# Two-layer decoder on 8 cores: channel attention with the scores made a second time, channels on the partitions, instead of turned probabilities

## What was changed

Channel attention: the scores are made as before, but only for their largest. One row of each head's keys that was zero is set to 1 (`lift`), so that this row of the queries is added to every score of that query. The negated largest are written as columns of a zeroed tile (`toplift`), turned, and added to the queries (`lower`, into `xnj`); a second product, with the key channels on the partitions, then gives scores that are already lowered by their largest. ScalarE takes the exponential of both chunks in one instruction, straight into `xpT`. The sums come from a second product beside the values, with ones (`onez`), and VectorE divides at the end. Rounding and clipping of the quantised weights go to GpSimd, the search for the largest weight to the end of the first stage. Sparse FFN: gate and up products are made in halves, the comparisons are counted by TensorE in bf16 (`wins`), and `add_residual` stands ahead of the norm. `w0k` is loaded ahead of `ident`, and three numbers of `keep_warm` matmuls are lower.

```diff
@@ constants
-WARM_A0, WARM_C0, WARM_F0, WARM_A1, WARM_A2, WARM_M0 = 10, 2, 3, 3, 6, 12
-WARM_STEP, WARM_Q, WARM_ON, WARM_EXP = 1, 3, 8, 4
-WARM_BREAK = 4
+WARM_A0, WARM_C0, WARM_F0, WARM_A1, WARM_A2, WARM_M0 = 10, 2, 1, 0, 6, 12
+WARM_STEP, WARM_Q, WARM_ON, WARM_EXP = 1, 3, 8, 3
...
+    lift = np.zeros((P, XJ), np.float32)
+    for j in range(XJ):
+        lift[[lift_row(j, r) for r in range(R)], j] = 1.0
     feature = np.arange(MC * P) // EI
     return {
         "c_ident": np.eye(P, dtype=np.float32),
         "c_rope": np.ascontiguousarray(rope).astype(np.float32),
...
+        "c_cols": np.concatenate([parity, turn, lift], 1).astype(np.float32),
@@ load_all
     load(k.x[:, :], "x", "x")
+    load(k.w0k[:, :, :], "w0k", "w0k")
     load(k.ident[:, :], "c_ident", "ident")
-    load(k.w0k[:, :, :], "w0k", "w0k")
     load(k.rope[:, :, :], "c_rope", "rope")
     load(k.w0q[:, :, :], "w0q", "w0q")
@@ self_attention, vector
                     dve.wait_ge(k_rotated, 1)
+            dve.wait_ge(i["ctx"], LOADS["ctx"])
+            mask_biases(k, dve)
         else:
...
-            dve.wait_ge(i["ctx"], LOADS["ctx"])
-            mask_biases(k, dve)
+            largest_weights(k, dve)
     return Stage(gpsimd=gpsimd, tensor=tensor, scalar=scalar, vector=vector)
@@ prepare_values
-    pool.wait_ge(k.blank, 1)
+    pool.wait_ge(k.loaded["bf"], LOADS["bf"])
+    nc.gpsimd.tensor_scalar(k.minusb[:, :], k.identb, -1.0, None, ALU.mult)
+    nc.gpsimd.memset(k.toplift[:, :, :, :], 0.0)
+    nc.gpsimd.memset(k.onez[:, :, :], 0.0).then_inc(k.blank, 1)
+    pool.wait_ge(k.blank, 2)
+    for j in range(XJ):
+        nc.gpsimd.memset(k.onez[:, j, XD * j:XD * j + XD], 1.0)
     pool.wait_ge(k.ctxT_ready, 1)
     for kc in range(KC):
         for j in range(XJ):
@@ spread_keys
     for j in range(XJ):
-        ins = k.nc.scalar.activation(k.keys[:, j, :], k.ctx[:, :], ACT.Copy, scale=k.mine[:, j:j + 1])
+        ins = k.nc.scalar.activation(k.keys[:, j, :], k.ctx[:, :], ACT.Identity, bias=k.lift[:, j:j + 1], scale=k.mine[:, j:j + 1])
     ins.then_inc(k.keys_ready, 1)
@@ channel_attention
     norm = Norm(k, "c0")
...
+    names = "q_ready s_done max_ready max_turned lowered t_done exp_done pv_done"
+    q_ready, s_done, max_ready, max_turned, lowered, t_done, exp_done, pv_done = (k.sem("c0_" + n) for n in names.split())
+    def bank(b):
+        return k.psum[:, b, :].rearrange("p (c n) -> p c n", c=KC)
+    S = [[bank(b) for b in by_turn] for by_turn in ((0, 1, 2, 3), (4, 5, 6, 0), (5, 6, 0, 1), (6, 0, 1, 2))]
+    T = [[bank(b) for b in by_turn] for by_turn in ((1, 2, 3, 4), (2, 3, 4, 5), (3, 4, 5, 6), (0, 3, 1, 2))]
+    NUM, SUM = k.psum[:, 7, 0:D], k.psum[:, 7, D:2 * D]
     CV = NUM
...
+    LAST = XJ - 1
+    ALL, LOW, HIGH = slice(0, P), slice(0, P // 2), slice(P // 2, P)
+    def scores_of(n, qc):
+        return S[1][0][:, 1, :] if (n, qc) == (0, 1) else S[n // R][n % R][:, qc, :]
+    def largest_of(heads):
+        return heads + 1
     def gpsimd(pool):
         norm.gpsimd(pool)
+        round_weights(k, pool)
+        scale_diagonals(k, pool)
     def tensor(pe):
...
+        def scores(j, qc):
+            for r in range(R):
+                rows = slice(32 * r, 32 * r + 32)
+                last = nc.tensor.matmul(scores_of(R * j + r, qc), k.xn[rows, qc * P:(qc + 1) * P], k.keys[rows, j, :], start=True, stop=True)
+                if qc == KC - 1 or (j, r) == (0, 0):
+                    last.then_inc(s_done, 1)
+        def turn_largest(j, rows, out):
             for qc in range(KC):
...
+                last = nc.tensor.transpose(out[rows, 0, qc * P:(qc + 1) * P], k.toplift[:, j, qc, rows], k.ident[:, :])
+            last.then_inc(max_turned, 1)
+        def lowered_scores(j, tiles):
+            for lc in range(KC):
+                for r in tiles:
                     rows = slice(32 * r, 32 * r + 32)
...
+                    last = nc.tensor.matmul(T[j][r][:, lc, :], k.keys[rows, j, lc * P:(lc + 1) * P], k.xnj[rows, j % 2, :], start=True, stop=True)
+                    if lc == KC - 1:
+                        last.then_inc(t_done, 1)
+        def values(j, tiles):
+            for out, w in ((NUM, None), (SUM, k.onez)):
                 for lc in range(KC):
...
+                    for r in tiles:
+                        by = k.vz[:, lc, R * r + j, :] if w is None else w[:, j, :]
+                        last = nc.tensor.matmul(out[32 * r:32 * r + 32, :], by, k.xpT[:, j % 2, r, lc, :], start=w is None and j == 0 and lc == 0,
+                                                stop=j == LAST and lc == KC - 1, skip_group_check=True)
+            last.then_inc(pv_done, 1)
         context_values_product(k, pe, CV)
         keep_warm(k, pe, WARM_C0, bank=5)
         pe.wait_ge(k.keys_ready, 1)
+        pe.wait_ge(q_ready, 1)
         scores(0, 0)
+        pe.wait_ge(q_ready, 2)
         scores(0, 1)
         norm.wait_stored(pe)
...
+        pe.wait_ge(max_ready, largest_of(1))
+        for qc in range(KC):
+            scores(1, qc)
         pe.wait_ge(k.ctx_operands, 1)
...
+        keep_warm(k, pe, WARM_EXP, bank=7)
+        pe.wait_ge(max_ready, largest_of(R))
+        turn_largest(0, ALL, T[0][0])
+        pe.wait_ge(lowered, 1)
+        pe.wait_ge(max_ready, largest_of(R + 1))
+        lowered_scores(0, range(R))
+        pe.wait_ge(k.values_ready, 1)
+        for j in range(1, LAST):
+            pe.wait_ge(max_ready, largest_of(R * (j + 1)))
+            pe.wait_ge(exp_done, R * (j - 1) + 1)
+            scores(j + 1, 0)
+            pe.wait_ge(exp_done, R * (j - 1) + 2)
+            turn_largest(j, ALL, T[j][0])
+            scores(j + 1, 1)
+            pe.wait_ge(exp_done, R * j)
+            if j == 1:
+                values(j - 1, range(R))
+            pe.wait_ge(lowered, j + 1)
+            pe.wait_ge(max_ready, largest_of(R * (j + 1) + 1))
+            lowered_scores(j, range(R))
+            if j > 1:
+                values(j - 1, range(R))
+        pe.wait_ge(max_ready, largest_of(R * LAST + 2))
+        turn_largest(LAST, LOW, T[LAST][0])
+        pe.wait_ge(lowered, LAST + 1)
+        pe.wait_ge(exp_done, R * (LAST - 1) + 1)
+        lowered_scores(LAST, (0, 1))
+        pe.wait_ge(max_ready, largest_of(XP))
+        turn_largest(LAST, ALL, T[LAST][2])
+        pe.wait_ge(lowered, LAST + 2)
+        lowered_scores(LAST, (2, 3))
+        pe.wait_ge(exp_done, R * LAST)
+        values(LAST - 1, range(R))
+        pe.wait_ge(exp_done, R * LAST + 2)
+        values(LAST, (0, 1))
+        pe.wait_ge(exp_done, XP)
+        values(LAST, (2, 3))
     def scalar(act):
         norm.store_x(act)
         context_values(k, act, CV)
...
         for n in range(XP):
...
+            j, r = n // R, n % R
+            act.wait_ge(t_done, n + 1)
+            if j >= 2:
+                act.wait_ge(pv_done, j - 1)
+            nc.scalar.activation(k.xpT[:, j % 2, r, :, :], T[j][r], ACT.Exp).then_inc(exp_done, 1)
         nc.scalar.activation(k.warm[:, :], k.zero[:, :], ACT.Silu)
     def vector(dve):
...
+        def largest(n):
+            j, r = n // R, n % R
+            column = lift_row(j, r)
+            for qcs in ((0, 1), (1, 2)) if n == 0 else ((0, 2),):
+                qcs = slice(*qcs)
+                dve.wait_ge(s_done, qcs.stop if n == 0 else n + 2)
+                src = scores_of(0, qcs.start).unsqueeze(1) if n == 0 else S[j][r]
+                nc.vector.tensor_reduce(k.toplift[:, j, qcs, column:column + 1], src, AX.X, ALU.max, negate=True).then_inc(max_ready, 1)
+        def lower(j, rows, out, n):
+            dve.wait_ge(max_turned, n)
+            if j >= 2:
+                dve.wait_ge(t_done, R * (j - 1))
+            nc.vector.tensor_tensor(k.xnj[rows, j % 2, :], k.xn[rows, :], out[rows, 0, :], ALU.add).then_inc(lowered, 1)
         norm.moments(dve)
         step = k.step
...
             nc.vector.tensor_scalar(chunk, chunk, k.rstd[:, :], None, ALU.mult).then_inc(q_ready, 1)
-        largest_weights(k, dve, 0)
...
+        scale_weights(k, dve)
+        dve.wait_ge(k.blank, 2)
+        for r in range(R):
+            largest(r)
+        largest(R)
+        lower(0, ALL, T[0][0], 1)
+        for j in range(1, LAST):
+            for r in range(1, R):
+                largest(R * j + r)
+            lower(j, ALL, T[j][0], j + 1)
+            largest(R * (j + 1))
+        largest(R * LAST + 1)
+        largest(R * LAST + 2)
+        lower(LAST, LOW, T[LAST][0], LAST + 1)
+        largest(R * LAST + 3)
+        lower(LAST, HIGH, T[LAST][2], LAST + 2)
+        dve.wait_ge(pv_done, XJ + 1)
+        step(nc.vector.reciprocal(k.xgain[:, :], SUM))
+        step(nc.vector.scalar_tensor_tensor(k.xgain[:, :], NUM, k.biascol[:, 8:9], k.xgain[:, :], ALU.mult, ALU.mult))
         norm.wait_stored(dve)
         nc.vector.tensor_tensor(k.x[:, :], k.x[:, :], k.xgain[:, :], ALU.add).then_inc(k.x_ready, 1)
@@ sparse_ffn
+    WINS = [k.psum[:, b, :].rearrange("p (i n) -> p i n", n=P) for b in (0, 2)]
```

(151 more changed lines are left out.)

86 lines of the change are left out of this document (7 added, 79 removed).

## The program it belongs to

```python
x = x + _L0_attn_ref(_layernorm(x), ...)
x = x + _L0_xattn_ref(_layernorm(x), ctx_2048, ctx_2048, gamma)   # channel attention
x = x + _L0_ffn_ref(_layernorm(x), w_gate, w_up, w_down)          # sparse FFN
...
def _L0_xattn_ref(q, k, v, gamma):       # q, k, v: (16, 64, 256); 8 heads of 8 rows each
    qh = q.reshape(B, h, dq, Lq); kh = k.reshape(B, h, dq, Lk); vh = v.reshape(B, h, dv, Lk)
    qk = einsum('bhdq,bhdl->bhql', qh, kh) * scale      # 256 x 256 per head
    sm = softmax(qk, axis=-1)
    return gamma * einsum('bhql,bhdl->bhdq', sm, vh).reshape(B, Dv, Lq)

def _L0_ffn_ref(x, w_gate, w_up, w_down):
    h = silu(x @ w_gate) * (x @ w_up)                   # 1024 wide
    # of every 4 neighbours in h the 2 of largest magnitude are kept, the others set to 0
    return sparsify_2to4(h) @ w_down
```

## The kernel as it stood

| | |
|---|---|
| median of 3 timed runs | 120.16 us (120.05 to 124.65) |
| profiled execution, its own time | 119.65 us |
| its span (slowest of 8 cores; all 117.3 to 117.7) | 117.7 us |
| busy share: TensorE / VectorE / ScalarE / GpSimd | 88% / 61% / 45% / 7% |
| granted TensorE clock in all 40 slices of the span | 9 tenths or more of full speed |
| chain that ended last, by engine | PE 56%, issue 16%, DVE 16%, DMA 4%, ACT 4% |
| exponentials of channel attention (L829), 128x256, x32 | 475 ns each, and 205 ns for each reading of its sum |

### One profiled run, no edit

How to read it: one execution, slowest core, us unless ns; L and a number is a source line. 1 busy time by engine, 2 the same in 40 slices (tenths; PEclk the granted TensorE clock), 3 DMA queues, 4 the chain that set the end, 5 groups by cost and what they waited for, 6 DMA issues and landing times.

```text
span 117.7 us, 2220 instructions; the slowest of 8 cores (117.3 to 117.7 us)
## 1 busy us (share of the span) xinstructions
PE 103.8 (88%) x835; PEld 71.7 (61%) x835; DVE 72.2 (61%) x220; ACT 52.5 (45%) x155; POOL 8.2 (7%) x24
## 2 busy tenths in 40 slices
PE   7767999879799999799769898998897999999991
PEld 2245566356466647499547664763473488999780
DVE  5535776798999995407984347496876758023501
ACT  5204747596887968736602557212341152221000
POOL 3200311000000000900001000010000100000000
PEclk9999999999999999999999999999999999999999
DMA  4799999999999820000000000000000000000001
GB/s 72 135 277 266 303 320 328 340 372 336 349 333 328 322 92 0 6 0 0 0 0 0 0 6 0 0 0 0 8 0 0 0 6 0 0 0 0 0 0 45
DMA packets 4507, 12.49 MB, mean 106 GB/s; under 512 B 1409, under 2 KB 2401, under 8 KB 3730
## 3 DMA queue, kind: packets, MB, share of 16 engines
q1 hardware_dynamic: 4498, 12.37, 34.1%
HBM read 12.23 MB, written 0.13 MB: 105 GB/s over the span
## 4 chain that ended last, share of the span: by engine, by line
PE 56%; issue 16%; DVE 16%; DMA 4%; ACT 4%; POOL 1%; SPq 1%; POOLq 1%; DVEq 0%
PE psum L1292 10%; PE psum L944 6%; PE psum L769 5%; PE psum L1314 5%; PE psum L781 4%; DMA w0k<-w0k_dram 4%; PE psum L789 3%; ACT xprob L829 3%; PE psum L385 2%; DVE negmax L872 2%; DVE rowmax L430 2%; PE psum L573 2%; PE psum L373 2%; PE psum L283 2%; PE psum L520 2%
## 5 line engine op out<-in xcount | busy, mean ns | idle before, releaser
L283 PE MATMUL psum<-one 128*128 128x512 bf16 x76 | 20.8, 402 | 0.9 <-POOL one L479 0.9
L829 ACT ACTIVATE xprob<-psum,negmax 128x256 f32<-128x256 f32 x32 | 14.8, 475 | 3.9 <-DVE negmax L872 3.9
L283 PEld LDWEIGHTS psum<-one 128*128 128x128 bf16 x76 | 7.5, 104 | 8.6 <-issue 2.5
L872 DVE TENSOR_REDUCE negmax<-psum 128x2 f32<-128x512 f32 x16 | 10.7, 686 | 1.9 <-PE psum L769 1.9
L781 PE MATMUL psum<-ident,xprob 128*128 128x128 f32 x64 | 9.3, 281 | 2.3 <-ACT xprob L829 1.4
L781 PEld LDWEIGHTS psum<-ident,xprob 128*128 128x128 f32 x64 | 6.8, 140 | 6.2 <-ACT xprob L829 4.1
L769 PE MATMUL psum<-keys,xn 32*128 32x256 f32 x64 | 8.0, 400 | 0.0
L858 DVE COPY xpT<-psum 128x512 f32<-128x512 f32 x11 | 7.4, 683 | 0.1
L430 DVE TENSOR_REDUCE rowmax<-psum 128x4 f32<-128x256 f32 x12 | 4.8, 418 | 4.3 <-PE psum L365 4.3
L232 POOL TENSOR_TENSOR rstd<-moments,minushalf 128x1 f32<-128x1 f32 x5 | 2.9, 571 | 62.3 <-DVE moments L206 62.3
L1292 PE MATMUL psum<-xnT,wmg 128*128 128x128 f32 (+1 forms) x52 | 6.7, 280 | 0.0
(11 more groups left out here) (210 smaller groups left out, 180.3 us busy)
## 6 DMA issues: line engine op xcount, KB each, us to landing
wmg<-wmg_dram SPq DMA_DIRECT2D x1, 1632.0 KB, 11.1
wmu<-wmu_dram SPq DMA_DIRECT2D x1, 1632.0 KB, 16.4
wmd<-wmd_dram SPq DMA_DIRECT2D x1, 1536.0 KB, 18.5
wgate<-wgate_dram SPq DMA_DIRECT2D x1, 1024.0 KB, 9.8
wup<-wup_dram SPq DMA_DIRECT2D x1, 1024.0 KB, 12.6
wdown<-wdown_dram SPq DMA_DIRECT2D x1, 1024.0 KB, 15.9
raw<-raw_dram SPq DMA_DIRECT2D x1, 512.0 KB, 6.3
w1qk<-w1qk_dram SPq DMA_DIRECT2D x1, 512.0 KB, 14.8
```

The lines of the kernel that those rows point to most:

```text
L283: k.nc.tensor.matmul(k.psum[:, bank, :], k.one[:, :].broadcast_to([P, P]), k.one[:, :].broadcast_to([P, 512]), start=True, stop=True)
L829: last = nc.scalar.activation(k.xprob[:, n % 4, qc, :], SB[:, n % R, qc, :], ACT.Exp, bias=k.negmax[:, n, qc:qc + 1], accum_out=k.xsum[:, ...
L872: nc.vector.tensor_reduce(k.negmax[:, n, :], SB[:, n % R, :, :], AX.X, ALU.max, negate=True).then_inc(max_ready, 1)
```

## Expected

The prediction took TensorE to bound channel attention. It summed 120.16 + 1.0 (stage) - 0.85 (FFN) - 0.75 (warming matmuls) - 0.3 (earlier `w0k`) = 119.3 us, range 116.8 to 121.8.

## Measured

The edit cost 2.7% of the run time.

The changed kernel takes 123.31 us (median; 120.10 before): 2.7% slower, ratio 1.027 with an interval of 1.023 to 1.031. I had said 119.3 us, at most 121.8. (On the chip of the last two experiments neighbouring pairs of cores, in the kernel before as well, at times ran with a mean clock of 0.97 or less; there I compare the runs without such pairs.)

A forecast was written before the change was run, and what follows sets the result against it.

The forecast's parts named there:

- TensorE bounds channel attention: Channel attention: the chain of waits runs through TensorE's transposes, scores and values, 5.3 us a turn before the change.
- a middle turn: Channel attention: 1.1 + 1.1 for scores, 0.25 for two transposes, 2.3 for values, 4.75 us of TensorE work.
- 0.5 us of waiting: Channel attention: the loop through three engines leaves TensorE waiting about 0.5 us a turn.
- FFN, norm and load order: Outside channel attention: FFN -0.85 us, three warming matmuls on the path -0.75, earlier `w0k` -0.3.
- the term of +1 us for the stage: Channel attention: the stage ends 1 us later than before, range 0 to 2.5 us.
- some 2 us more: Last turn of channel attention: split in two halves over two row groups, it loses some 2 us more.
- A score product over four row groups: Channel attention: 1.16 us per eight matmuls, so both score products together cost about what one did.
- sixteen value products: Channel attention: values doubled by the sums, sixteen matmuls a turn, 2.3 us.
- The FFN: FFN: tail of 6.2 us becomes about 4.7; counts of group 0 add 0.65 us ahead; net -0.85 us.
- the three warming matmuls: Outside channel attention: the three warming matmuls on the path, 0.76 us, go; -0.75 us in the sum.
- The load order: Start of the kernel: loading `w0k` earlier gives perhaps 0.3 us.
- The rival named in the prediction: Channel attention: loop binds every turn, last values do not overlap, 3 to 4 us more; slower by over 2%: 0.10.

The follow-up runs named there:

- the last two experiments: Changed kernel, old load order, warming matmuls added in third and last turn and around the FFN's norm: last turn split, ratio 1.015; last turn whole, ratio 0.990.

## Afterwards

### Why the prediction was wrong

The prediction said that TensorE bounds channel attention, that a middle turn has 4.75 us of its work and 0.5 us of waiting (5.3 us before), that the stage ends 1 us later all the same, that FFN, norm and load order give back 1.9 us, and that the sum is 0.9 us faster. The kernel became 3.2 us slower. The step that failed is the term of +1 us for the stage: it measured +3.2. Beside it the clock had no term at all.

**The main cause: channel attention takes 3.2 us more on a core with a full clock (28.6 us instead of 25.5), and 2.4 us of it is the split of its last turn.** The prediction put the stage at +1.0 us, range 0 to 2.5, although it gave the split "some 2 us more". With the last turn done whole, in a kernel with the old load order, the time was 120.8 us instead of 123.35, cores with a full clock went from about 119.5 us to about 117.3, and the stage from 28.6 to 26.3 us. The split doubles what is in series (turn the largest, add, score: 4.0 us for two rounds, 2.1 for one), since four products over two row groups take 1.13 us, as long as eight over four (1.15). The values of the last turn lose too: with four column groups together 1.98 us, in two halves about 2.6 (4.50 for two turns, less 1.86). What it was to win, an earlier start of the last exponentials, is worth little: two of them take 1.1 us. Done whole, the last turn still takes 6.1 us where it took 5.2 before.

**The term that was forgotten: the reciprocal.** The sums were 128x32 numbers with the query channels on the partitions (347 ns for all, and not on the chain); they are now spread over 128x256 with the channels on the free axis, and their reciprocal takes 1.77 us at the very end of the stage, where no other engine has anything to do for it. From the last values to the next norm it is 2.8 us instead of 1.0. With a copy in its place (0.42 us) the cores with a full clock fell from about 119.7 to 118.4. The prediction had only named the transposes, scores, values and exponentials, and counted the end as if it were as before.

**The waits in the middle turns were put too small.** The loop through VectorE and ScalarE left TensorE waiting 0.7 us in the second turn and 1.5 in the third, 1.1 on average and not 0.5. The work was 4.75 us a turn as predicted, and the two turns together took 11.75 us, as before: there the turn of 5.3 us was the third, and the second had a wait of 0.9 us and took 6.4. This is read from the traces; no run changed it. The first turn became 2.0 us shorter. So the stage is +2.4 (split) +1.0 (rest of the last turn) +1.8 (behind the values) -2.0 (first turn), about 3.2 us.

**The step that was absent: the clock.** The kernel before had the full clock in all slices, and the prediction took every matmul at that. The new stage leaves TensorE idle in pieces of 0.5 to 0.9 us, the norm behind it has two warming matmuls fewer and two idle pieces of about 1 us, and on one core a late `ident` made one of 1.55. In the stage and behind that load the granted clock fell from 1.0 to 0.5. Over the four runs of the changed kernel two to seven cores show it; a core of 119.6 us mostly became one of 120.7 to 121.5, and the slowest core counts. Filling the gaps inside the stage only moved the loss to the norm (six cores in the profiled run, median 123.6 us). Filling those too kept every core at 1 up to 60 us in the profiled run, and one run in which every core kept the clock took 121.5 us with the split still in place; in another a single core lost it and the time was 123.2. So the clock costs the slowest core some 1.8 us, by that one run, and 1.7 by the cores of the changed kernel (121.4 against 119.7 us). That the idle pieces are behind it is well supported: with the whole last turn two to six cores lost the clock in each of six runs, and with the gaps filled in addition none did in five, but for pairs of neighbours (at 96 us and later where a profile shows them; the kernel before had such pairs too). Which of the pieces it takes on a given core stays open, as cores of the same run differ.

**The steps that held, and small misses.** A score product over four row groups cost what was said (1.15 to 1.2 us for eight), and sixteen value products took 1.86 us where 2.3 was put. The FFN gave 0.5 us instead of 0.85, as its tail shrank to 5.0 us and not 4.7, and the norm ahead of it got longer (GpSimd's power 0.74 us instead of 0.56). Without the three warming matmuls the path was 0.5 us shorter, not 0.75, for the norm's own work then ends last. The load order gave nothing that can be seen, where 0.3 was put: on cores with a full clock the first scores start at 20.8 to 21.1 us, at 20.6 to 21.1 in the kernel before. With the old channel attention in the rest of the new kernel the time was 120.1 us (ratio 0.998): one microsecond less on most cores, no gain clear of noise on the slowest. The rival named in the prediction, 122.5 us through a loop that binds every turn and last values that do not overlap, had the right side and in part the right places: the waits of the loop ate up what the middle turns saved, and the halves of the last values do take longer. But the largest parts, the second round of the last turn and the reciprocal, stand outside that loop.

The sum as it should have stood, on a core with a full clock: +3.2 for the stage, -0.5 for the FFN, -0.5 for the norm behind it, makes +2.2 (117.5 to 119.7 us). With 1.7 for the clock the slowest core comes to 121.4 us, 3.7 more than the slowest before (117.7); the times of the two profiled executions differ by 3.6 us, the medians by 3.2.

### What to carry to other kernels

Splitting the last round of a pipeline in halves can cost as much for each half as for the whole where the work is spread over row groups: here four score products over two groups took 1.13 us and eight over four 1.15. Count both halves in series before hoping for the overlap. When a layout change moves a reduction's result to another axis, cost every operation on that result by its new shape, the reciprocal first. Count a loop through three engines wait by wait, as the waits can eat up what the bounding engine saves. And when a change adds waits to an engine that was always busy, look at the granted clock of every core: one that loses it sets the time, and a gap that is filled may hand the loss to the next gap.

### What the runs showed of the hardware

The reciprocal of 128x256 f32 from PSUM took 1758 ns, a copy of the same shape 0.42 us, and a reciprocal of 128x32 347 ns. The Trainium skill, "VectorE: DVE Perf Modes", section "First, the fixed hardware budget", says that reciprocal is done by an iterated division with a repeat count of 8; the trace agrees that it is far dearer than a copy, but by 4.2 times.

In the four runs of the changed kernel two to seven cores lost the clock; in the profiled one they lost it at different places of the same program (4 to 12, 32 to 40 and 40 to 48 us). Core 5 of the changed kernel in windows of core time; behind the window's length stand the busy times of PE, PEld, DVE, ACT and POOL, then the granted clock, the DMA share and GB/s:

```profile
34.00:36.00 2.00, 1.14 (x16) 1.05 (x16) 1.89 (x3) 0.00 (x0) 0.00 (x0) 0.68 0.97 353
36.00:38.00 2.00, 2.00 (x24) 0.85 (x20) 0.00 (x0) 1.04 (x3) 0.00 (x0) 0.50 1.00 326
```

The granted clock of a window is 1.00 (2.4 GHz), 0.50 (1.2 GHz) or a value between, where the level changed inside the window. The Trainium skill, "TensorE: Matmul & The Clock Gate", section "What's actually happening", states these two levels and no others, and the windows agree.
